# One block for all stages, normalisation chains shortened and split in column halves

**Profiler page.** The page is one execution under the profiler, slowest core; times in us unless marked ns, Lnnn a source line. Parts: engine busy times, 40 slices in busy tenths (PEclk is TensorE's granted clock), DMA queues, the critical chain, the costliest instruction groups (busy, mean ns, idle before and its releaser), DMA issues. The chain is left out here.

```text
span 1916.8 us, 50813 instructions
## 1 busy us (share of the span) xinstructions
PE 1903.9 (99%) x19361; PEld 1708.7 (89%) x19362; DVE 1201.8 (63%) x2113; ACT 1014.5 (53%) x1132; POOL 4.3 (0%) x16
## 2 busy tenths in 40 slices
PE   9999999999999999999999999999999999999999
PEld 7989999999898999999889999999989999867998
DVE  7566676667667576666766766676676775436322
ACT  5455455555544555455554555545455454634864
POOL 0000000000000000000000000000000000000000
PEclk9999999999999999999999999999999999999999
DMA  7556555565656656566565565656556555454784
GB/s 212 149 154 169 142 153 159 155 157 142 167 147 156 169 132 157 154 159 156 152 167 144 149 166 140 166 140 162 150 156 165 141 153 128 108 219 147 279 303 165
DMA packets 128396, 310.92 MB, mean 162 GB/s; under 512 B 33889, under 2 KB 33889, under 8 KB 109665
## 3 DMA queue, kind: packets, MB, share of 16 engines
q1 hardware_dynamic: 95952, 214.10, 43.7%
q10 hardware_dynamic: 32400, 96.22, 15.9%
HBM read 153.95 MB, written 0.52 MB: 81 GB/s over the span
## 5 line engine op out<-in xcount | busy, mean ns | idle before, releaser
L376 ACT ACTIVATE probs<-sc 128x1024 f32<-128x1024 f32 x784 | 769.8, 1025 | 730.6 <-PE sc L789 594.9
L748 PE MATMUL kp<-x_combos,weights_r 128*128 128x256 f32 x4032 | 536.0, 280 | 0.0
L748 PEld LDWEIGHTS kp<-x_combos,weights_r 128*128 128x128 f32 x4032 | 491.5, 188 | 28.7 <-issue 28.4
L773 PE MATMUL vp<-more_weights,x_combos 128*128 128x256 f32 x4032 | 515.7, 277 | 0.0
L773 PEld LDWEIGHTS vp<-more_weights,x_combos 128*128 128x128 f32 x4032 | 485.3, 188 | 0.6 <-issue 0.4
L789 PE MATMUL sc<-rows_r,k_stack_r 96*128 96x256 f32 x3136 | 436.6, 280 | 0.1
L789 PEld LDWEIGHTS sc<-rows_r,k_stack_r 96*128 96x128 f32 x3136 | 396.3, 189 | 2.8 <-issue 1.6
L583 DVE TENSOR_TENSOR parts<-parts,kp 128x512 f32<-128x512 f32 x240 | 164.4, 685 | 325.7 <-PE kp L748 325.7
L809 PE MATMUL acc<-probs,v 128*32 128x256 f32 x6272 | 354.4, 380 | 0.0
L809 PEld LDWEIGHTS acc<-probs,v 128*32 128x32 f32 x6272 | 196.4, 110 | 131.0
L520 DVE TENSOR_TENSOR x_combos<-ctx_raw,x_combos 128x512 fp32r<-128x512 f32 x240 | 166.2, 692 | 8.2
(11 more groups left out here) (159 smaller groups left out, 852.8 us busy)
## 6 DMA issues: line engine op xcount, KB each, us to landing
k_stack_r<-k_rows_hi SPq DMA_DIRECT2D x784, 64.0 KB, 2.3
k_stack_r<-k_rows_lo SPq DMA_DIRECT2D x784, 64.0 KB, 2.3
k_stack_r<-k_stack_r SPq DMA_DIRECT2D x196, 256.0 KB, 3.0
ctx_raw<-ctxT_dram ACTq DMA_DIRECT2D x47, 1024.0 KB, 6.4
weights<-w_all_dram ACTq DMA_DIRECT2D x176, 256.0 KB, 3.6
w_raw<-w_all_dram SPq DMA_DIRECT2D x44, 1024.0 KB, 4.8
weights<-wqk_dram SPq DMA_DIRECT2D x2, 1024.0 KB, 11.7
probs<-wkT_dram SPq DMA_DIRECT2D x2, 512.0 KB, 5.3
```

The costliest lines, as they stand in the source:

```text
L376: nc.scalar.activation(probs[:, place(par, n), :], sc[g % 2][:], ACT.Sigmoid).then_inc(probs_ready, 1)
L748: last = nc.tensor.matmul(k2[:, r, :], wk[i - 1][:, k, a, r * P:(r + 1) * P], xc[:, i - 1, k, b, :], start=i in FRESH and r == 0 and n == ...
L773: last = nc.tensor.matmul(v2[:, r, :], xc[:, i - 1, k, b, r * P:(r + 1) * P], wv_c[i - 1][:, k, a, :], start=i in FRESH and r == 0 and n == 0,
```

**Timings so far.**

| what | value |
|---|---|
| time, median of 3 | 1924.5 us |
| span of the profiled execution | 1916.8 us |
| TensorE busy over the span | 1903.9 us (99%) |
| VectorE / ScalarE busy over the span | 1201.8 / 1014.5 us |
| TensorE busy from 1693.4 to 1711.5 us | 15.57 of 18.10 us |
| TensorE busy from 1743.6 to 1752.8 us | 8.47 of 9.20 us, zeros included |
| granted clock in both stretches, and in the MLP's first 29.2 us | 1.00 |
| one tile's chain on 128x512: residual add, bn_stats, bn_aggr, + EPS | 0.69, 0.69, 0.18, 0.15 us |
| ... root (ScalarE), reciprocal, normalise, four transposes | 0.20, 0.16, 0.55, 0.66 us |
| load of a ScalarE table, and its first use | 1.28, 0.20 us |

**Reference program.**

```python
def _layernorm(x, axis=-1, eps=1e-05):
    m = jnp.mean(x, axis=axis, keepdims=True)
    v = jnp.var(x, axis=axis, keepdims=True)
    return (x - m) / jnp.sqrt(v + eps)
...
    x = x + _L0_xattn_ref(_layernorm(x, axis=-1), ctx_1024, ctx_1024, Wq, Wk, Wv, Wo)
    x = x + _L0_attn_ref(_layernorm(x, axis=-1), Wqk, bqk, Wv, bv, Wn, bn, Wo, bo)
    x = x + _L0_ffn_ref(_layernorm(x, axis=-1), w1_w, w1_s, w2_w, w2_s, h1_w, h1_s, h2_w, h2_s, w3_w, w3_s)
```

**Modification.** All stages go into one block, so engines no longer meet between stages; waits on semaphores of the stage before stand in its place. EPS enters the root as its bias, so its VectorE instruction goes. In front of self-attention ScalarE, not VectorE, copies the transposed rows, and the second tile's transposes stand ahead of the last product of the first tile's values. In front of the MLP the second tile is projected and added in two column halves, the first tile is normalised by ScalarE, the second by VectorE in two halves, and rounding goes in three parts. Some keep_clock products go, the MLP's table load moves ahead, and the loads of bo and of the first MLP weights wait for the last reads of the buffers that they overwrite. A tile "eps" of one column is added ahead of the large tiles.

```diff
-    def __init__(self, nc, dve, x, xn, stats, mv, chain, var_ready, sd_ready, done, xn_ready):
+    def __init__(self, nc, dve, x, xn, stats, mv, chain, var_ready, sd_ready, done):
         self.nc, self.dve, self.x, self.xn, self.stats, self.mv = nc, dve, x, xn, stats, mv
-        self.chain, self.var_ready, self.sd_ready, self.done, self.xn_ready = chain, var_ready, sd_ready, done, xn_ready
+        self.chain, self.var_ready, self.sd_ready, self.done = chain, var_ready, sd_ready, done
+
+    def sums(self, a, at, part):
+        self.chain.wait(self.chain.add(self.nc.vector.bn_stats(self.stats[:, part, :], self.x[:, a, at])))
+
+    def variance(self, a, parts):
+        self.nc.vector.bn_aggr(self.mv[:, a, 0:2], self.stats[:, parts, :]).then_inc(self.var_ready, 1)
 
     def moments(self, a):
-        nc, mv = self.nc, self.mv
-        self.chain.wait(self.chain.add(nc.vector.bn_stats(self.stats[:, a, :], self.x[:, a, :])))
-        self.chain.wait(self.chain.add(nc.vector.bn_aggr(mv[:, a, 0:2], self.stats[:, a, :])))
-        nc.vector.tensor_scalar_add(mv[:, a, 2:3], mv[:, a, 1:2], EPS).then_inc(self.var_ready, 1)
-
-    def normalised(self, a):
-        nc, mv = self.nc, self.mv
+        self.sums(a, slice(0, E), a)
+        self.variance(a, a)
+
+    def inverse(self, a):
         self.dve.wait_ge(self.sd_ready, self.done + a + 1)
-        self.chain.wait(self.chain.add(nc.vector.reciprocal(mv[:, a, 3:4], mv[:, a, 2:3])))
-        nc.vector.tensor_scalar(self.xn[:, a, :], self.x[:, a, :], mv[:, a, 0:1], mv[:, a, 3:4],
-                                ALU.subtract, ALU.mult).then_inc(self.xn_ready, 1)
-
-
-def roots(nc, act, mv, var_ready, sd_ready, done):
-
-    for a in range(LT):
-        act.wait_ge(var_ready, done + a + 1)
-        nc.scalar.activation(mv[:, a, 2:3], mv[:, a, 2:3], ACT.Sqrt).then_inc(sd_ready, 1)
+        self.chain.wait(self.chain.add(self.nc.vector.reciprocal(self.mv[:, a, 3:4], self.mv[:, a, 2:3])))
+
+    def normalised(self, a, at, xn_ready):
+        mv = self.mv
+        self.nc.vector.tensor_scalar(self.xn[:, a, at], self.x[:, a, at], mv[:, a, 0:1], mv[:, a, 3:4],
+                                     ALU.subtract, ALU.mult).then_inc(xn_ready, 1)
+
+
+def root(nc, act, keep, mv, var_ready, sd_ready, done, a):
+
+    act.wait_ge(var_ready, done + a + 1)
+    nc.scalar.activation(mv[:, a, 2:3], mv[:, a, 1:2], ACT.Sqrt, bias=keep["eps"][:]).then_inc(sd_ready, 1)
 
...
-        def sem(name):
-            return stack.enter_context(nc.semaphore(name))
-
+        sem, block = keep["sem"], keep["block"]
...
-        block = stack.enter_context(nc.Block())
         x_rows = x[0].rearrange("(a p) n -> p a n", p=P)
         SCALE = float(D) ** -0.5
         MOVED = HG * 16
+        keep |= {"v_made": v_made, "v_sum": v_sum, "o_projected": o_projected, "v1_ready": v1_ready,
+                 "xn1T_ready": xn1T_ready}
...
             chunks(act, one)
             table(nc, keep, ACT.Sqrt)
-            roots(nc, act, mv, var_ready, sd_ready, LT)
-            table(nc, keep, ACT.Exp)
+            for a in range(LT):
+                root(nc, act, keep, mv, var_ready, sd_ready, LT, a)
+                if a == LT - 1:
+                    table(nc, keep, ACT.Exp)
+                act.wait_ge(xn1T_made, a + 1)
+                nc.scalar.activation(keep["xnT"][:, :, a * P:(a + 1) * P], sc[0][:, a * E:(a + 1) * E].rearrange(
+                    "p (k l) -> p k l", k=KE), ACT.Copy).then_inc(xn1T_ready, 1)
...
             dve.wait_ge(x_loaded, 32)
-            norm = Layernorm(nc, dve, x1, keep["xn"], stats, mv, own, var_ready, sd_ready, LT, xn1_ready)
-
-            def transposed(a):
-                dve.wait_ge(xn1T_made, a + 1)
-                nc.vector.tensor_copy(keep["xnT"][:, :, a * P:(a + 1) * P],
-                                      sc[0][:, a * E:(a + 1) * E].rearrange("p (k l) -> p k l", k=KE)
-                                      ).then_inc(xn1T_ready, 1)
-
+            norm = Layernorm(nc, dve, x1, keep["xn"], stats, mv, own, var_ready, sd_ready, LT)
             for a, projected in enumerate((kp, vp)):
                 dve.wait_ge(o_projected, a + 1)
                 nc.vector.tensor_tensor(x1[:, a, :], x1[:, a, :], projected[:], ALU.add).then_inc(x1_ready, 1)
                 dve.wait_ge(x1_ready, a + 1)
                 norm.moments(a)
-                norm.normalised(a)
-                transposed(a)
+                norm.inverse(a)
+                norm.normalised(a, slice(0, E), xn1_ready)
             dve.wait_ge(bv_loaded, 16)
             for a, made in enumerate((kp, vp)):
                 dve.wait_ge(v1_made, a + 1)
                 nc.vector.tensor_tensor(keep["v"][:, a, :], made[:], bias, ALU.add).then_inc(v1_ready, 1)
-            dve.wait_ge(v1_ready, LT)
...
+                    if a == 0 and k == KE - 1:
+                        transpose_norm(1)
...
-            transpose_norm(1)
...
+        HALVES = (slice(0, HE), slice(HE, E))
+        out_p = (qk_p[0][:].rearrange("p b n -> p (b n)"), qk_p[1][:, 0, :], st_p[:, 2, 0:HE])
+        xT_p = (norm_of(0), xT_psum[:, 1, 0:2 * P].rearrange("p (k l) -> p k l", k=2),
+                st_p[:, 3, 0:2 * P].rearrange("p (k l) -> p k l", k=2))
+
+        def x_part(x, n):
+
+            return x[:, :, 0:P] if n == 0 else x[:, 2 * n - 2:2 * n, P:L]
...
+            sp.wait_ge(keep["v_sum"], (NC - 1) * 5)
             sp.dma_start(bo_sb[:], bo.partition_broadcast(P)).then_inc(bo_loaded, 16)
+            sp.wait_ge(keep["v_made"], (NC - 1) * 7)
...
+            pool.wait_ge(keep["o_projected"], LT)
...
-            roots(nc, act, mv, var_ready, sd_ready, 0)
-            for a in range(LT):
-                act.wait_ge(xT_made, a + 1)
-                nc.scalar.activation(x_hi[:, :, a * P:(a + 1) * P], norm_of(a), ACT.Copy).then_inc(x_rounded, 1)
+            root(nc, act, keep, mv, var_ready, sd_ready, 0, 0)
+            act.wait_ge(shift_ready, 1)
+            nc.scalar.activation(xn[:, 0, :], x2[:, 0, :], ACT.Identity, bias=mv[:, 0, 4:5],
+                                 scale=mv[:, 0, 3:4]).then_inc(xn_ready[0], 1)
+            root(nc, act, keep, mv, var_ready, sd_ready, 0, 1)
+            for n in range(3):
+                act.wait_ge(xT_made, n + 1)
+                nc.scalar.activation(x_part(x_hi, n), xT_p[n], ACT.Copy).then_inc(x_rounded, 1)
+            table(nc, keep, ACT.Silu)
...
-            norm = Layernorm(nc, dve, x2, xn, stats, mv, Chain(dve, chain), var_ready, sd_ready, 0, xn_ready)
-            for a in range(LT):
-                dve.wait_ge(out_made, a + 1)
-                nc.vector.tensor_tensor(x2[:, a, :], qk_p[a][:].rearrange("p b n -> p (b n)"), x1[:, a, :],
-                                        ALU.add).then_inc(x2_ready, 1)
-                dve.wait_ge(x2_ready, a + 1)
-                norm.moments(a)
-                norm.normalised(a)
-            for a in range(LT):
-                dve.wait_ge(x_rounded, a + 1)
-                nc.vector.tensor_tensor(x_lo[:, :, a * P:(a + 1) * P], norm_of(a), f32(x_hi[:, :, a * P:(a + 1) * P]),
+            own = Chain(dve, chain)
+            norm = Layernorm(nc, dve, x2, xn, stats, mv, own, var_ready, sd_ready, 0)
+
+            def summed(n, a, at):
+                dve.wait_ge(out_made, n + 1)
+                nc.vector.tensor_tensor(x2[:, a, at], out_p[n], x1[:, a, at], ALU.add).then_inc(x2_ready, 1)
+                dve.wait_ge(x2_ready, n + 1)
+                norm.sums(a, at, n)
+
+            summed(0, 0, slice(0, E))
+            norm.variance(0, 0)
+            summed(1, 1, HALVES[0])
+            norm.inverse(0)
+            nc.vector.tensor_scalar(mv[:, 0, 4:5], mv[:, 0, 0:1], mv[:, 0, 3:4], -1.0,
+                                    ALU.mult, ALU.mult).then_inc(shift_ready, 1)
+            summed(2, 1, HALVES[1])
+            norm.variance(1, slice(1, 3))
+            norm.inverse(1)
+            for at in HALVES:
+                norm.normalised(1, at, xn_ready[1])
+            for n in range(3):
+                dve.wait_ge(x_rounded, n + 1)
+                nc.vector.tensor_tensor(x_part(x_lo, n), xT_p[n], f32(x_part(x_hi, n)),
                                         ALU.subtract).then_inc(keep["x_split"], 1)
...
+                    pe.wait_ge(keep["v1_ready"], LT)
...
+            pe.wait_ge(keep["xn1T_ready"], LT)
             queries_keys(0)
...
-            def project(a, groups):
+            def project(n, groups):
+                a, at = (0, slice(0, E)) if n == 0 else (1, HALVES[n - 1])
                 for g in groups:
                     pe.wait_ge(cx_ready, g + 1)
-                    last = nc.tensor.matmul(qk_p[a][:], cT[:, g, a * P:(a + 1) * P], wo_sb[:, g, :],
+                    last = nc.tensor.matmul(out_p[n], cT[:, g, a * P:(a + 1) * P], wo_sb[:, g, at],
                                             start=g == 0, stop=g == G - 1)
                 if g == G - 1:
                     last.then_inc(out_made, 1)
...
```

(48 more changed lines are left out.)

**After the run.** The edit hardly moved the run time (-0.22%).

The kernel after takes 1918.89 us (median of 22 runs, 1912.78 to 1919.60); the kernel before 1921.93 us (22 runs, 1918.78 to 1925.02). The ratio is 0.9978, 95% interval 0.9969 to 0.9987: faster by 0.22%, or 4.2 us of 1921.93. The two medians themselves are 3.04 us apart, and no run of the kernel before took the 1921.93 us: it is the middle between two groups of runs.

A forecast was written before the change was run, and what follows sets the result against it. TensorE, 99% busy and mostly in the cross-attention loop, was taken to bound the kernel. Seam gains of 2.1 and 2.5 us, plus 0.1 from the first normalisation, took 1924.5 to 1919.8 us, range 1917.6 to 1922.2.

The forecast's parts named there:

- First seam: Between cross-attention's last value product and self-attention's first query product: dropping the meeting, 1.3 us, and an earlier second projection, 0.8 us, together 2.1 us.
- The 1.26 us of meeting: Ahead of self-attention's first query product: without the meeting it follows the last value product at once, about 1.3 us.
- The earlier transposes, EPS in the root and ScalarE's copy: In front of self-attention: the second projection follows the first after 0.66 us of transposes, at about 1705.8 instead of 1706.61, 0.8 us.
- Second seam: In front of the MLP: its first product begins at about 1750.25 instead of 1752.77, 2.5 us sooner.
- The order laid out from the old durations: VectorE's chain before the MLP from 1743.63, halves at about 0.35 us: last x_lo at 1750.2 instead of 1751.29.
- That the branch is hidden behind x_lo: Ahead of the MLP: the branch is read while x_lo is made; if not hidden, less gain, near 1921.5 us.
- The first normalisation: Ahead of the cross-attention: being shorter, it may give 0.1 us more.
- the start that all was subtracted from: Whole kernel: 1924.5 us taken as the time before the change, from which the gain of 4.7 us was subtracted.
- the MLP's 160 us and its end keep their lengths: MLP to the kernel's end: the MLP's 160 us and its end stay as long as before.
- The feared loss: Cross-attention loop, about 1650 us: shifted data and instruction addresses slow it 0.5%, about 1928 us; slower by over 0.2%: chance 0.05.

**Why the prediction was right where it was, and what it missed.**

The forecast was 1919.8 us (1917.6 to 1922.2), faster by over 0.2% most likely. Measured: 1918.89 us, ratio 0.9978 (0.9969 to 0.9987), with the runs of before at a median of 1921.93 us. The interval reaches across 0.2%, but the direction is clear. The seams were sized well; that the median lies in the range as well is in part luck, see the point on the start further down.

**The main cause.** The gain is time that TensorE no longer waits between the stages. In the traces, counted from the output projection of the cross-attention, the MLP's first product comes at 54.67 us instead of 59.38: 4.71 us. Three parts make it up: one block instead of three, with the four products of zeros ahead of the MLP gone, 1.93 us (57.45 us with that alone); TensorE reading its branch (whether the weights are exact) before it waits for the MLP's input, 0.99 us (56.46 with that added); the shorter chains, 1.79 us, what remains to 54.67. With the three blocks put back into the kernel after, the last of the MLP's input came 1.78 us sooner than before, which bears the last part out. Some 0.5 us comes before the output projection, see below.

**First seam (in front of self-attention), forecast 2.1 us: 2.25 measured.** The 1.26 us of meeting, forecast as 1.3, gave 1.43 with the block alone. Most of them were VectorE's last addition (0.69 us, ended 0.53 us before the first query product), which the meeting waited for. The earlier transposes, EPS in the root and ScalarE's copy gave 0.83, forecast 0.8. Of these 0.2 us come ahead of the first projection of the values and 0.6 behind its start; the forecast's own terms, 1701.63 + 3.67 + 0.66, come to 1705.96 for the second projection and not to its 1705.8.

**Second seam (in front of the MLP), forecast 2.5 us: 2.46 measured** (39.75 us from first query product to last x_lo became 38.72, 1.48 from there to the MLP became 0.05). Here x_lo is what rounding leaves of the MLP's input, the last thing made of it. The order laid out from the old durations held in its sum: last x_lo forecast at 1750.2 less 2.1, thus 1748.1, and seen at 1747.95. Two durations in it were too short. The root, with EPS read from a tile as its bias, took 0.29 us where 0.20 had been, and ScalarE's normalisation, with scale and bias from tiles, 0.81 us where its copy of the same size took 0.60. The Trainium skill, "ScalarE: Activation LUTs", section "What ACT_TABLE_LOAD costs", has about 93 ns more for each such operand, one and two here; the traces agree (0.09 and 0.21 us). The roots had slack. The normalisation had none: the chain of waits runs through it (ScalarE, 1744.14), the first tile's four transposes and four products of zeros, and reaches the second tile's transposes at 1746.37, though the first half of that tile was normalised at 1746.12. What was lost there was won at other places, as VectorE's aggregate came 0.3 us ahead of the forecast (1745.14; 1747.5 less 2.1 is 1745.4). The chain also starts later than it need: in either kernel the first tile's projection was there 0.41 us before VectorE, busy with a split of weights of 2.29 us, began to add it.

**That the branch is hidden behind x_lo** was a condition of that sum, and it was true for a reason that the forecast did not name: the wait for the input moved behind the branch. With one block and the wait in its old place the branch stood open, at 1.05 us, of which the load of its flag took 0.49; with the wait moved, 0.04 us were left.

**The first normalisation, ahead of the cross-attention, forecast 0.1 us, was mis-sized: about 0.5.** The first product of the cross-attention's queries comes at 22.52 to 22.69 us in the four profiled kernels with the old normalisation (the kernel before; it in one block; the same with the branch first; it with eight small products ahead of the MLP) and at 21.99 to 22.17 in the four with the new one. At the end of the loop the means of the two sets are 0.66 us apart, but the sets scatter (1693.39 to 1693.81 and 1692.54 to 1693.34), and the profiles before and after differ by 0.05 us there. In the kernel before TensorE waited 0.40 us for the normalised rows ahead of that first product, and VectorE, busy with other work in the same order, now skips two instructions of 0.15 us with their gaps. That these two make the difference is argued from the timeline, not tried alone.

**What was missed is the start that all was subtracted from.** 1924.5 us was not the time of the kernel before but its upper level; the other, at 1919.1 us, had already shown in the profile's own span of 1916.8 us. The rows give 4.71 us and 0.5 to 0.7 ahead of them, 5.2 to 5.4 us, and the times at the same level 5.6 and 6.0. The forecast 1919.8 is the upper level (1919.1 measured), and the median of 22 fell there since 14 of 22 runs did; the 8 runs near 1913.2 us lie below the range. Had four runs more drawn the lower level, the median would have lain there too: that it didn't is luck. It was also too sure that "the MLP's 160 us and its end keep their lengths": it took 160.01 us in the profile before and 165.97 after, without a wait in either.

**Whether the change made the upper level likelier is open.** In the runs of the result it came in 11 of 22 before and 14 of 22 after; in two later sets of runs the kernel before drew it in 5 of 30 and 6 of 19. What is shown is that the draw hangs on what runs right ahead of the MLP: eight small products there took the kernel before from 5 of 30 to 8 of 10 at the upper level, and a product of zeros ahead of every unit (32 products) of the first three layers took the kernel after to 0 of 10.

**The feared loss, a slower cross-attention loop by shifted addresses, did not come.** Its groups cost the same: 536.0 and 515.7 us for the key and value products, in both profiles.

**The chains without the block gain nothing**: 1920.36 us, ratio 1.0009 (0.9996 to 1.0023). That is the kernel after with its three blocks put back. TensorE is then idle for 3.46 us ahead of the MLP, its granted clock falls to 0.51, and the first MLP layer takes 32.00 instead of 29.30 us. 1.0 us of that idle time is ScalarE's table load, which the change has moved ahead and which the meeting waits for. With the meetings gone the idle time is 1.04 us and the granted clock stays at 1.00 without the four products of zeros ahead of the MLP. Whether zeros put back, or the load left in its place, would save the chains' gain in three blocks was not tried.

**What to carry to other kernels.**

Where stages meet, look for three separate costs: the meeting, the registers and branch that are read behind it, and the chain whose end they wait for. A meeting waits for the slowest engine, also for work that the next stage doesn't need: here an addition of 0.69 us on VectorE, and a table load of 1.28 us once it stood ahead of the meeting. Move the reading of a branch ahead of the last wait, and take products of zeros away only when the gap that they filled has gone. Before subtracting from a measured time, check that the profile with its rows is of the same level as that time (here the time is the span plus 1.7 us), and look at single runs, not the median: a gain of 5 us can be drowned by a draw of 6 us.

**What was not expected of the hardware.**

A dense run of weight load and product pairs (fp32r, 128x128 weights, 256 columns) goes at one of two steady steps, 113.3 or 117.8 ns per product, both at a granted clock of 1.00. The difference is 4.4 ns per product also with 512 columns (228.9 and 233.3 ns). In the eight traces an undisturbed run keeps its step for over 1000 products; changes showed only in the first ten or so, or where the layer and the shape changed. The cross-attention loop has both as well: its value products come in runs of 12, 336 of them; 54 before and 55 after step at 118 ns and the rest at 113, and 48 of these in either trace are the one run of each chunk that stands behind key products and scores instead of right behind key products. What in TensorE keeps the step wasn't found.

The Trainium skill, "TensorE: Matmul & The Clock Gate", section "Back-to-back issue gap", has N / 2.4 + 2.5 ns at full clock for the gap of an isolated product, and says that this counts too little at small N, as it has no time for the weight load. For 256 columns that is 109.2 ns, an estimate from that page; both measured steps are longer.
